# Rotary sums as steps of their own, row maxima turned by a rounded product, later first maxima, and one store moved, in a macaron block

**Profile.** The page is one execution under the profiler, slowest core; times in us unless marked ns, Lnnn a source line. Parts: engine busy times, 40 slices in busy tenths (PEclk is TensorE's granted clock), DMA queues, the critical chain, the costliest instruction groups (busy, mean ns, idle before and its releaser), DMA issues.

```text
span 633.5 us, 9151 instructions; the slowest of 8 cores (619.8 to 633.5 us)
## 1 busy us (share of the span) xinstructions
PE 565.4 (89%) x3340; PEld 353.6 (56%) x3340; DVE 422.0 (67%) x1022; ACT 282.0 (45%) x608; POOL 252.6 (40%) x143
## 2 busy tenths in 40 slices
PE   0687979898889898978999999998999999997896
PEld 0434756676768676544445544555555653475763
DVE  4775797657548588867668676684767748447542
ACT  2426224421301012537646576463665668721643
POOL 1180431044072358606654396543647286110000
PEclk9968998999999999989999989998799998999999
DMA  7912035313584836899302960029600070000011
GB/s 177 300 49 91 2 104 179 132 37 99 181 182 147 187 100 146 181 212 146 114 1 44 205 152 0 1 43 202 156 1 0 2 229 22 1 2 2 0 67 66
DMA packets 49692, 62.75 MB, mean 99 GB/s; under 512 B 4304, under 2 KB 31952, under 8 KB 49584
## 3 DMA queue, kind: packets, MB, share of 16 engines
q1 hardware_dynamic: 49568, 61.79, 38.3%
q10 hardware_dynamic: 80, 0.39, 0.4%
HBM read 39.63 MB, written 22.64 MB: 98 GB/s over the span
## 4 chain that ended last, share of the span: by engine, by line
PE 57%; DMA 13%; DVE 12%; ACT 8%; SPq 5%; issue 3%; POOL 2%; DVEq 0%; ACTq 0%; POOLq 0%
PE ps L1102 10%; PE ps L1128 9%; PE ps L1145 9%; PE ps L459 9%; DMA s_q<-q_t 8%; PE ps L1165 5%; SPq L970 4%; DMA f_x_sb<-in_x 3%; PE ps L1760 3%; POOL f_products L373 2%; ACT s_probs L1203 2%; PE ps L447 2%; PE ps L1110 2%; ACT s_hid L1840 2%; DVE f_xn L603 2%
## 5 line engine op out<-in xcount | busy, mean ns | idle before, releaser
L1203 ACT ACTIVATE s_probs<-ps 128x512 f32<-128x512 f32 (+3 forms) x384 | 162.6, 502 | 75.5 <-PE ps L1128 72.0
L1230 DVE TENSOR_REDUCE s_chunk_max<-ps 128x1 f32<-128x512 f32 x192 | 126.0, 683 | 44.1 <-PE ps L1102 43.9
L1068 POOL TENSOR_TENSOR s_sums<-s_probs 128x2048 f32<-128x2048 f32 (+1 forms) x26 | 111.3, 4281 | 79.2 <-ACT s_probs L1203 45.7
L1102 PE MATMUL ps<-s_k,s_q 96*128 96x512 f32 (+1 forms) x320 | 120.0, 432 | 15.4 <-DMA s_q<-q_t 8.8
L1128 PE MATMUL ps<-s_q,s_k 106*128 106x512 f32 (+3 forms) x384 | 119.1, 380 | 3.7 <-ACT s_probs L1203 2.6
L459 PE MATMUL ps<-f_w_mm,f_xt 128*128 128x512 f32 x480 | 118.8, 398 | 3.0 <-DVE f_projected L642 2.3
L373 POOL TENSOR_TENSOR f_products<-f_projected,f_rope 128x512 f32<-128x512 f32 x48 | 60.6, 1289 | 131.3 <-DVE f_projected L645 127.0
L459 PEld LDWEIGHTS ps<-f_w_mm,f_xt 128*128 128x128 f32 x480 | 89.1, 189 | 24.1 <-DVE f_projected L642 2.7
L1227 DVE CUSTOM_DVE_ANT_0 ps<-ps,s_masks_bf 128x256 f32<-128x256 f32 (+1 forms) x128 | 70.9, 563 | 33.9 <-PE ps L1102 33.7
L1102 PEld LDWEIGHTS ps<-s_k,s_q 96*128 96x128 f32 x320 | 60.5, 198 | 58.7 <-ACT s_probs L1203 15.7
L1128 PEld LDWEIGHTS ps<-s_q,s_k 106*128 106x128 f32 x384 | 69.7, 193 | 37.1 <-ACT s_probs L1203 21.4
(11 more groups left out here) (101 smaller groups left out, 673.2 us busy)
## 6 DMA issues: line engine op xcount, KB each, us to landing
s_k<-k_t SPq DMA_DIRECT2D x21, 512.0 KB, 13.0
k_t<-f_qk_parts SPq DMA_DIRECT2D x32, 256.0 KB, 3.4
s_q<-q_t SPq DMA_DIRECT2D x21, 256.0 KB, 14.2
q_t<-f_qk_parts SPq DMA_DIRECT2D x16, 256.0 KB, 2.9
v_all<-f_projected SPq DMA_DIRECT2D x4, 1024.0 KB, 6.2
s_v<-v_all SPq DMA_DIRECT2D x8, 512.0 KB, 15.7
f_x_sb<-in_x SPq DMA_DIRECT2D x3, 1024.0 KB, 7.3
f_projected<-in_w_qkv SPq DMA_DIRECT2D x4, 768.0 KB, 13.8
```

Of the source, the lines that this page charges most:

```text
L1068: eng.tensor_tensor(out, source, probs[:, tile_at[x] % PROB_SLOTS, :, c0:], ALU.add)\
L1102: mm = pe.matmul(bank[:, 0:width], q_sb[a][0:3 * DH, h, row:row + P], k_sb[a][0:3 * DH, h, GTOK * c:GTOK * c + width], start=True, stop=True)
L1203: act.activation(probs[:, tile % PROB_SLOTS, h, c0:GTOK], ps[:, bank_of["st", hg, g, t, h], c0:GTOK], ACT.Exp)\
L1230: dve.tensor_reduce(largest, scores, AX_X, ALU.max).then_inc(max_free, 1)
```

**Starting point.**

| | before |
|---|---|
| median of 3 runs | 632.24 us (630.99 to 644.11) |
| the profiled execution: time | 635.37 us |
| the profiled execution: span of the slowest core | 633.5 us (cores: 619.8 to 633.5) |
| PE busy | 565.4 us (89%) |
| DVE busy | 422.0 us (67%) |
| ACT busy | 282.0 us (45%) |
| POOL busy | 252.6 us (40%) |
| chain that ended last | PE 57%, DMA 13%, DVE 12%, ACT 8%, sync queue 5% |

**Reference program.**

```python
def ffn(x, Win, bin_, W1, b1, W2, b2, Wout, bout):
    s = einsum('btd,dm->btm', x, Win) + bin_
    h = relu(s[..., None] * W1 + b1)
    g = einsum('btmh,mh->btm', h, W2) + b2
    return einsum('btm,md->btd', g, Wout) + bout

def attn(x, Wqkv, bqkv, Wproj, bproj):          # H = 16 heads of DH = 32
    q, k, v = split(heads(x @ Wqkv.T + bqkv))
    q = q * rope + rotate(q) * (1.0 - rope)
    k = k * rope + rotate(k) * (1.0 - rope)
    att = softmax(where(causal, q @ k.T / sqrt(DH), -inf))
    return (att @ v) @ Wproj.T + bproj

x = x + 0.5 * ffn(layernorm(x))                 # x is 4 x 2048 x 512, f32
x = x + attn(layernorm(x))
x = x + 0.5 * ffn(layernorm(x))
```

**Modification.** Four things are changed, with the constants of the clock models.

- In the first stage the sum of the rotary products on DVE is no longer part of the step "rope" but a step "join" of its own. FirstClock puts it in the order at the time at which it takes its inputs to be there; POOL's products stay with "rope".
- The negated maxima are turned by a matrix product of the rounded type with a copy of the identity of that type (ident_mm, made once by ScalarE), where before a float32 transpose was used. The low part is written rounded for it.
- The first products for maxima begin three steps further on in the first stage's order.
- The store of V for group 2 goes to the sync queue behind the early load of keys and queries; it was issued behind the group's last projection, ahead of that load. The stores of the other groups stay.

```diff
--- before.py
+++ after.py
@@ -116,14 +116,16 @@
         elif kind == "rope":
             at = [(g, "qkv", n[0], 1)]
         elif kind == "turn_qk":
-            at = [(g, "rope", TURNED[n[0]][0])]
+            at = [(g, "join", TURNED[n[0]][0])]
+        elif kind == "join":
+            at = [(g, "rope", *n)]
         ready = max([self.done.get(y, 1e9) for y in at if y[0] >= 0], default=0.0)
 
         return ready + ((3.8, 11.0, 3.0)[min(g, 2)] if x == ("stats", 0) else 0.0)
 
     def start(self, g, x):
         if x[0] not in self.TENSOR:
-            return self.needs(g, x) if x[0] == "stats" else -1.0 if self.needs(g, x) < 1e8 else 1e9
+            return self.needs(g, x) if x[0] in ("stats", "join") else -1.0 if self.needs(g, x) < 1e8 else 1e9
         b = self.bank(x[0])
         return max(self.needs(g, x), self.banks[b][self.uses[b] % 2])
 
@@ -143,9 +145,10 @@
             done = self.hold("dve", self.needs(g, x), 3.6 if n == [0] else 1.6)
         elif kind == "norm":
             done = self.hold("dve", self.hold("act", self.needs(g, x), 0.4), 2.2)
+        elif kind == "rope":
+            done = self.hold("pool", self.needs(g, x), 4.9 if n[0] in OWN_TILES else 2.5)
         else:
-            own = n[0] in OWN_TILES
-            done = self.hold("dve", self.hold("pool", self.needs(g, x), 4.9 if own else 2.5), 1.1 if own else 0.6)
+            done = self.hold("dve", self.needs(g, x), 1.1 if n[0] in OWN_TILES else 0.6)
         self.done[g, *x] = done
 
 
@@ -161,7 +164,7 @@
         second[len(second) - KC if g == KG - 1 else len(second):] = (
             normal + second[-KC:] + turned if g == KG - 1 else normal + turned)
         for j in range(GT):
-            heads += [(g, ("rope", j))] + [(g, ("turn_qk", h)) for h in range(HALVES) if TURNED[h][0] == j]
+            heads += [(g, ("rope", j)), (g, ("join", j))] + [(g, ("turn_qk", h)) for h in range(HALVES) if TURNED[h][0] == j]
         projections += [(g, x) for x in Q_USES]
     streams = [second, prepare, heads, forward, projections]
     while any(streams):
@@ -182,8 +185,8 @@
     turn_at = {x: n for n, x in enumerate(turns)}
     f_uses, q_uses = F_USES, Q_USES
     f_owner = ["dve" if x[0] in ("s", "ffn") else "act" for x in f_uses]
-    ident, sel, win, b_in, w1, b1, w2, b2, w_out, masks_bf = (small[n] for n in (
-        "ident", "sel", "win", "b_in", "w1", "b1", "w2", "b2", "w_out", "masks_bf"))
+    ident, ident_mm, sel, win, b_in, w1, b1, w2, b2, w_out, masks_bf = (small[n] for n in (
+        "ident", "ident_mm", "sel", "win", "b_in", "w1", "b1", "w2", "b2", "w_out", "masks_bf"))
     stats, mean_var, var_eps, std, rstd = (small[n] for n in ("stats", "mean_var", "var_eps", "std", "rstd"))
 
     with ExitStack() as ctx:
@@ -340,6 +343,7 @@
                     load_first_operands(sp)
                 if (g, kind, *x) == LOAD_EARLY_AT:
                     load_early_operands(sp)
+                    store_v(KG - 2)
                 if (g, kind, *x) == LOAD_SECOND_AT:
                     load_second_queries(sp)
                 if kind == "turn_qk":
@@ -348,7 +352,7 @@
                     store_x(g)
                 elif (kind, *x) == ("norm", 1):
                     reload_x(g)
-                elif (kind, *x) == Q_USES[-1]:
+                elif (kind, *x) == Q_USES[-1] and g != KG - 2:
                     store_v(g)
                 elif (kind, *x) == ("rope", GT - 1):
                     reload_rope(g)
@@ -360,7 +364,7 @@
                 if j == 0:
 
                     pool.wait_ge(rope_in[slot], half * 16 + 16)
-                    pool.wait_ge(sel_set, 1)
+                    pool.wait_ge(sel_set, 2)
 
                 pool.wait_ge(q_free, g * len(q_uses) + (Q_BANKS + q_uses.index(("qkv", j, 1)) + 1))
 
@@ -424,7 +428,7 @@
                 use = f_uses.index(("hidden", j))
                 if j == 0:
                     wait_f_taken(pe, g, ("s",))
-                    pe.wait_ge(sel_set, 1)
+                    pe.wait_ge(sel_set, 2)
                 wait_f_bank(pe, g, use)
                 pe.matmul(ps_f[:, use % 2, :], sel[:, j, :], s_parts[:, :], start=True, stop=True)\
                   .then_inc(f_done, 1)
@@ -490,6 +494,8 @@
             def feed_forward_weights():
                 act.wait_ge(win_in, 32)
                 act.copy(win[:, 0, :, :], win32[:, :, :]).then_inc(win_high, 1)
+                act.wait_ge(ident_in, 16)
+                act.copy(ident_mm[:, :], ident[:, :]).then_inc(sel_set, 1)
                 act.wait_ge(sel_in, 16)
                 act.copy(sel[:, :, :], sel32[:, :, :]).then_inc(sel_set, 1)
 
@@ -666,7 +672,7 @@
                 dve.tensor_copy(w_mm[:, 0, kc, :], stage[:, kc, :]).then_inc(w_mm_high, 1)
 
             do = {"stats": statistics, "norm": norm, "turn": turn, "s": inputs,
-                  "ffn": ffn, "qkv": project, "rope": rotate, "turn_qk": turn_heads}
+                  "ffn": ffn, "qkv": project, "join": rotate, "turn_qk": turn_heads}
 
             for n, (g, (kind, *x)) in enumerate(steps):
                 if kind in do:
@@ -891,7 +897,7 @@
             sums_before[x] = n_sums
 
     q_sb, k_sb, v_sb, probs, sums, y_den = (memory[n] for n in ("q_sb", "k_sb", "v_sb", "probs", "sums", "y_den"))
-    ident, masks_bf, ones = (consts[n] for n in ("ident", "masks_bf", "ones"))
+    ident_mm, masks_bf, ones = (consts[n] for n in ("ident_mm", "masks_bf", "ones"))
     chunk_max, halves, neg_parts = (consts[n] for n in ("chunk_max", "halves", "neg_parts"))
 
     ones_set, pairs_in = sem("ones_set"), [sem("pairs_in0"), sem("pairs_in1")]
@@ -1107,8 +1113,8 @@
         wait_bank(pe, "rows", hg, g, h)
         pe.wait_ge(rows_ready, nth["low", hg, g, h])
         for r in range(GT):
-            mm = pe.transpose(ps[0:ONES_ROWS, bank_of["rows", hg, g, h], P * r:P * r + P],
-                              neg_parts[:, row_slot[hg, g, h], r, :], ident[:, :])
+            mm = pe.matmul(ps[0:ONES_ROWS, bank_of["rows", hg, g, h], P * r:P * r + P],
+                           neg_parts[:, row_slot[hg, g, h], r, :].bitcast(F32R), ident_mm[:, :], start=True, stop=True)
         mm.then_inc(scored, 1)
 
     def scores_t(pe, hg, g, t, h):
@@ -1249,8 +1255,9 @@
         elif kind == "low":
             slot = row_slot[x]
             dve.wait_ge(high_back, nth["back", *x])
-            dve.tensor_reduce(neg_parts[:, slot, :, 1], halves[:, slot, :, :], AX_X, ALU.add)\
-               .then_inc(rows_ready, 1)
+            with nc.allow_low_precision(reason="the row of low parts in q_sb has this type"):
+                dve.tensor_reduce(neg_parts[:, slot, :, 1].bitcast(F32R), halves[:, slot, :, :], AX_X, ALU.add)\
+                   .then_inc(rows_ready, 1)
         elif kind == "invert":
             hg, g, r = x
             n = unit_at[hg, g]
@@ -1310,7 +1317,7 @@
 
 
 
-LOAD_AT, BESIDE_AT, BESIDE_PACE = (KG - 2, "qkv", 0, 1), (KG - 2, "qkv", 3, 1), 1.1
+LOAD_AT, BESIDE_AT, BESIDE_PACE = (KG - 2, "qkv", 0, 1), (KG - 2, "qkv", 1, 2), 1.1
 LEAD, PACE, SLACK, TOGETHER, FLUSH = 64, 1.0, 0.0, 0.3, 1.0
 LOAD_EARLY_AT, LOAD_SECOND_AT = (KG - 1, "qkv", 0, 1), (KG - 1, "turn_qk", HALVES - 1)
 
@@ -1321,9 +1328,9 @@
     LOADED = 14.5
     RELOADED = 10.0
     HOP = {"pe": 0.28, "act": 0.16, "dve": 0.15, "pool": 0.15}
-    FREED = 58.0
+    FREED = 61.0
     BEHIND = 2.5
-    LANDED = {(0, 1, 0): 27.0, (0, 1, 1): 59.0, (0, 1, 2): 69.0, (1, 0, 3): 81.0, (1, 1, 3): 96.0}
+    LANDED = {(0, 1, 0): 30.0, (0, 1, 1): 64.0, (0, 1, 2): 77.0, (1, 0, 3): 90.0, (1, 1, 3): 105.0}
     SWITCH = 0.11
 
     def __init__(self):
@@ -1447,7 +1454,7 @@
         elif kind == "rows":
             ready = self.ready(x)
             n = self.use_bank(x)
-            pe = self.matmul(kind, ready, 0.45)
+            pe = self.matmul(kind, ready, 0.27)
             done = self.banks[n] = self.hold("act", pe, 0.5)
         elif kind == "st":
             hg, g, t, h = x[1:]
@@ -1936,7 +1943,7 @@
 
 
         consts = tensors(
-            ctx, ident=([P, P], F32), sel=([P, NE, P], F32R), win=([P, 2, KC, P], F32R), b_in=([P, 1], F32),
+            ctx, ident=([P, P], F32), ident_mm=([P, P], F32R), sel=([P, NE, P], F32R), win=([P, 2, KC, P], F32R), b_in=([P, 1], F32),
             w1=([P, NE], F32), b1=([P, NE], F32), w2=([P, NE, DH], F32), b2=([P, 1], F32), w_out=([P, D], F32),
             stats=([P, 2, GT, 6], F32), mean_var=([P, 2, GT, 2], F32), var_eps=([P, 2, GT], F32), std=([P, 2, GT], F32),
             rstd=([P, 2, 4, GT], F32), masks_bf=([P, 2, PARTNERS * P], BF16),
```

**Predicted.** PE, busy 89% of the span and 57% of the chain, was taken as the bound, with waits for loads around the first stage's end. Terms 5 + 2 + 1 + 2 = 10 us, taken as 9, gave 623 us, from 614 to 631.

**Effect.** New time over old: 0.987, so faster.

| | before | after |
|---|---|---|
| median | 632.24 us (3 runs) | 623.39 us (4 runs, 622.31 to 624.52) |
| ratio to before | | 0.987, 95% interval 0.9834 to 0.9907 |
| profiled execution: span of the slowest core | 633.5 us | 620.5 us |
| profiled execution: fastest core | 619.8 us | 614.9 us |
| PE busy | 565.4 us (89%) | 566.6 us (91%) |

The kernel is 1.3% faster, some 8 us. The ratio is taken over runs in which no die ran at a lower clock; of the kernel before two runs, 644.11 and 645.24 us, are left out of it, so it isn't 623.39 over 632.24. PE is busy for as long as before; what went is time in which it stood still. Before, DMA held 13% of the chain, now 3%; and the cores end within 5.6 us of each other, where they were 13.7 us apart. The slowest core sets the metric, so both show in it.

What follows compares the result with a forecast made beforehand.

Steps and rivals of the forecast that it cites:

- Rotary sums: First stage, DVE behind POOL's 5.06 us of products on the chain: a step of their own lets projections go first, 2 us.
- Row of maxima by rounded products: 32 steps turning four tiles each: rounded products save 0.25 us each, 7 us where PE is full, 5 us after losses.
- First maxima later: PE between 180 and 190 us, waiting for queries: projections could fill the longest wait, 3.5 us; counted as 2 us.
- V's store: Store issued at 246.99 us ahead of loads landing at 278.9: its 1 MB moves behind part of that load, 1 us.
- The way to slower: V's late store delays the last group's values, maxima crowd PE and DVE after 280 us: 646 us; over 2% slower, 0.04.

**Why the prediction was right, and which of its steps weren't.**

The forecast was 623 us, from 614 to 631; 623.39 us came out. The total was right, but none of its four terms was, and that their errors offset each other is luck.

- **Main cause.** Of the 1.3%, the rounded products for the row of maxima give 0.5% by themselves. The larger part, by difference some 0.8% or 5 us, is the work of two other parts together. The rotary sum as a step of its own keeps DVE from standing before POOL's products (its waits for them fall from 21.8 to 6.9 us on core 0), and group 0's first projection to group 1's takes 55.2 us and not 62.9. With the sums put back at POOL's step and all else kept, the kernel took 1.0024 times the time before, and this stretch 60.1 us. And the later first maxima keep that gain: with only the sums moved, the ratio was 0.9987, since PE then reached the first products for maxima ahead of the queries' load and waited for it 2.7 to 13.3 us by core. With the first maxima put back to their early place in the changed kernel, the ratio was 0.9928, against 0.987.
- **Rotary sums, said to be 2 us, "with little of PE's idle time to win".** This is the step that missed most. It was read from one wait, 5.06 us of POOL's products near 214 us, in a part of the profile where PE has little idle time. The stretch from 60 to 120 us wasn't looked at finely; there PE is busy only 7.09 of 10 us from 90 to 100 us, and the stretch got 7.7 us shorter. Nor was it seen that the gain depends on another part of the change: by itself this one gave a ratio of 0.9987.
- **Row of maxima by rounded products, said to be 0.25 us for each of 32 steps and 5 us in all.** The mechanism held, the size was off. Before, the step behind starts 0.36 us after the first of the four, now 0.24 us: 0.12 us each. The spans of the chain, 0.54 to 0.85 us, hold the modelled end of the last product and stretches at lower clock, and were the wrong measure of what the order pays. By itself this part gave a ratio of 0.9947, some 3.4 us with an interval of 1.4 to 5.3 us. The Trainium skill, Perfetto Trace Analysis, section Transposes, advises a transpose over a standard matmul for such work; here the measurement decides the other way, a rounded product against a float32 transpose: 223 ns for one against 272 ns, and 0.24 us against 0.36 us for four. A transpose of the rounded type was not run, so how much is the type's and how much the transpose's stays open.
- **First maxima later, said to be 2 us from a wait of 3.5 us.** The direction was right and the reading wrong. The 3.5 us wait ends at 278.93 us, at a later load; the first products for maxima waited only 1.15 us on core 0, and of the idle time between 180 and 190 us the larger part, 1.88 us, was a wait for a rotary sum. As a part of the change it is worth more than said: with the early place put back in the changed kernel, the stretch from the third group's first projection to the first unit of attention took 127.0 us and not 122.1, since the sums' new place makes that wait long.
- **V's store, said to be 1 us.** Nothing. The transfer that the prediction took for it, at 246.99 us on the chain, is a store of keys. The store that was moved left, in the kernel before, at 206.73 us, 1.1 us ahead of the early load at 207.83 us. With it put back in its old place, the kernel took 624.55 us, and PE waited for the load on no core.
- **The way to slower, 646 us by a late V and crowding after 280 us.** It didn't come. Fewer products for maxima inside the first stage (36 for 42) go with 2.1 us more from the last projection to the first unit of attention taken (45.1 us for 43.0), and not with 15. (15 us on top of 632 would have been 647.)

What in the profile before could have told: DVE's 21.8 us of waiting for POOL in front of the sums, 6 times. DVE was 67% busy and looked harmless, yet what stood behind those waits was PE's input.

**What to carry to other kernels.**

- An engine that takes its work in order and waits for a slower one holds up all that stands behind it, for engines with no part in that wait. Look at what is queued behind the wait, not at the engine's busy share; put the waiting step where its input is ready.
- When an order of steps gets shorter, check every step that was placed by hand against a load: here, with only the sums moved, the same step was reached 8 us sooner, and the gain was lost (ratio 0.9987) until it was moved too.
- Search idle time over the whole span with even windows before pricing a change. A chain followed through one stretch shows only that stretch.

**What the runs showed of the hardware.**

Small instructions of DVE got slower when POOL's products (about 1.25 us each) ran beside them. On core 0 of the kernel before, the norms' TENSOR_TENSOR and TENSOR_SCALAR instructions on 128x4 elements took 0.16 to 0.17 us 34 times, with no product beside them, and 0.47, 0.48, 0.76, 0.77, 1.21 and 1.23 us the six times that they overlapped one. Four of the six sit in the norm of group 1 and delay it by 3.0 us (3.69 us less four times 0.17). Two reciprocals of the same size overlapped products too and took 0.18 us, as all others. In the changed kernel one such instruction on core 0 overlaps a product, and took 1.20 us. The Trainium skill, SBUF — State Buffer, section Who interferes with whom, says that a DVE instruction with two SBUF inputs, or in a 2-port mode, contends with GpSimd, and that the loser fully blocks; the times here agree, since each delay is at most about one product of POOL.

A wait of PE costs more than itself. Behind its wait of 4.27 us in the kernel with only that norm moved up, twelve products took 5.49 us and not 2.96, with a mean granted clock of 0.66 in that window (80 to 90 us), a mix of the two levels 1.2 and 2.4 GHz; behind a wait of 3.15 us, with the sums put back at POOL's step in the changed kernel, they took 4.61 us.

The same wait for a load differs strongly by core: with only the sums moved, 2.7 us on core 4 and 13.3 us on core 6. In a metric of the slowest core a wait that few cores have is paid in full. Where PE has no such wait the cores end closer together: 5.2 to 8.3 us apart in the runs of the changed kernel and 5.9 to 10.8 with the sums put back, against 8.6 to 15.9 in the kernel before and 11.4 to 17.0 with only the sums moved.
